# Down projection in seven block products, over six passes of eight chunks

## The edit

Chunks 0 to 47 go through the down projection in six passes of 8 chunks. In each, the product is split two by two as well: chunk i and chunk 4 + i of the pass (inner features), the two halves of 512 tokens, and two neighbouring column blocks of 512. A down group `("d", q, u, p)` is the pair of tiles p and p + 4 in the column blocks 2u and 2u + 1: seven products of 4 matmuls, with four PSUM banks, seeded and finished in the way of the gate and up groups. VectorE makes the forms of the activations (`mix_rows`, once per pass and chunk pair) and of the weights (`unit4`, `unit3`, `unit1`, `unit67`, once for four down groups). Chunks 48 to 63 stay in the plain form, at the end. All groups run in one sequence with the PSUM halves in alternation; the first gate and up group of the next pass stands ahead of each down stage. The results of the down groups hold sums of neighbouring blocks, which `settle` takes apart beside later groups. The sums of the gate and up weights now have single buffers (`wsum`, `wrow`) or are made in place, `silu` of the first half is made in PSUM, and the activations lie in slots that `slot` and `freed` give.

```diff
+def sequence():
+    out = [("g", j) for j in range(3, 8)]
+    for q in range(NPASS):                       # NPASS = 6
+        out.append(("g", 8 * q + 8))
+        out += [("d", q, u, p) for u in range(2) for p in range(4)]
+        out += [("g", j) for j in range(8 * q + 9, 8 * q + 16 if q < NPASS - 1 else 64)]
+    return out
...
+def slot(j):
+    q, i = (j // 8, j % 8) if j < 48 else (6, j - 48)
+    return i if q == 6 else q % 2 if i == 0 else i + 1
...
+    def banks_of(x):
+        return DB[0:4] if x % 2 else DB[4:8]
...
+        def d_product(bk, rows, moving, first, last_wait=None):
+            for i in range(4):
+                if i == 3 and last_wait is not None:
+                    t.wait_ge(*last_wait)
+                mm = t.matmul(bk, rows(i), moving[:, i * 512:(i + 1) * 512],
+                              start=(first and i == 0), stop=(i == 3), skip_group_check=True)
+            return mm
...
+        # m43(x), a down group: m4 ahead of m3, but for the first of a pass
+            def m3():
+                row_free(x)
+                t.wait_ge(v_u3, 2 * q + u + 1)
+                d_product(b1, lambda i: chunk(q, i, 0, p), u3.ap(), True).then_inc(p_m3, 1)
+            def m4():
+                up_free(x)
+                t.wait_ge(v_u4, 2 * q + u + 1)
+                d_product(b2, lambda i: chunk(q, 4 + i, 1, p), u4.ap(), True,
+                          (v_a, 16 * q + 16)).then_inc(p_m4, 1)
...
+        # m1(x), a down group
+            t.wait_ge(v_af, 4 * q + 4)
+            t.wait_ge(v_u1, 2 * q + u + 1)
+            t.wait_ge(v_seed, x + 1)
+            d_product(b3, lambda i: mixed(i, 0, p), u1.ap(), False).then_inc(p_m1, 1)
...
+        # m5267(x), a down group
+            d_product(b1, lambda i: chunk(q, 4 + i, 0, p), unit(q, u, 3), False).then_inc(p_m5, 1)
+            d_product(b2, lambda i: chunk(q, i, 1, p), unit(q, u, 0), False).then_inc(p_m2, 1)
+            t.wait_ge(a_c, x + 1)
+            t.wait_ge(v_u6, 2 * q + u + 1)
+            d_product(b3, lambda i: mixed(i, 1, p), unit(q, u, 1), False).then_inc(p_m6, 1)
+            t.wait_ge(v_u7, 2 * q + u + 1)
+            d_product(b4, lambda i: mixed(i, 2, p), unit(q, u, 2), False).then_inc(p_m7, 1)
...
+        for x in range(1, NX):
+            m43(x)
+            m5267(x - 1)
+            m1(x)
+        m5267(NX - 1)
...
+        def unit4(q, u):                         # unit3 likewise: u3 = part 1 - part 3
+            b = BOF["d", q, u, 0]
+            for n in (2 * b, 2 * b + 2):
+                v.wait_ge(*loaded(n))
+            if q or u:
+                v.wait_ge(p_m4, XOF["d", q if u else q - 1, 0 if u else 1, 3] + 1)
+            v.tensor_tensor(u4.ap(), part(q, u, 2), part(q, u, 0), ALU.subtract).then_inc(v_u4, 1)
+        def unit1(q, u):
+            v.wait_ge(p_m1, XOF["d", q, u, 0])
+            v.tensor_tensor(u1.ap(), part(q, u, 0), part(q, u, 3), ALU.add).then_inc(v_u1, 1)
+        def unit67(q, u):
+            v.tensor_tensor(part(q, u, 1), part(q, u, 1), part(q, u, 0), ALU.add).then_inc(v_u6, 1)
+            v.tensor_tensor(part(q, u, 2), part(q, u, 2), part(q, u, 3), ALU.add).then_inc(v_u7, 1)
...
+        def finish_d(x):
+            places = [(p, 2 * u + 1, p_m5), (p + 4, 2 * u, p_m2), (p + 4, 2 * u + 1, p_m6), (p, 2 * u, p_m7)]
+            for i, (tt, hb, made_by) in enumerate(places):
+                o = out_tm.ap()[:, tt * 2048 + hb * 512:tt * 2048 + (hb + 1) * 512]
+                v.wait_ge(made_by, x + 1)
+                if q == 0:
+                    v.tensor_copy(o, banks_of(x)[i]).then_inc(v_o, 1)
+                else:
+                    v.tensor_tensor(o, o, banks_of(x)[i], ALU.add).then_inc(v_o, 1)
...
+        for x in range(1, NX):                   # VectorE
+            if is_g(x):
+                sum1(x)
+                if x + 1 < NX and not is_g(x + 1):
+                    unit4(XS[x + 1][1], 0)
+                    unit3(XS[x + 1][1], 0)
+                seed(x)
+                sums52(x)
+                sums76(x)
+            else:
+                if p == 0: unit1(q, u)
+                if p == 3 and u == 0: unit4(q, 1)
+                seed(x)
+                if p == 0 and u == 0: unit67(q, 0)
+                if p == 3 and u == 0: unit3(q, 1)
+            if is_g(x - 1):
+                finish_g(x - 1)
+                if j < 48 and j % 8 >= 4: mix_rows(j)
+            else:
+                finish_d(x - 1)
+            if not is_g(x) and e[2] == 1 and e[3] == 0:
+                unit67(e[1], 1)
+            if is_g(x) and 50 <= e[1] < 58:
+                settle(e[1] - 50)
```

More of the change, by code:

```diff
@@ L136, with is_g, g_of, d_of @@
 NFU = len(FU)
[L137 to L140, removed]
+NPASS = 6
+def sequence():
[5 more added lines that the diff above has]
+    return out
+XS = sequence()
+NX = len(XS)
+XOF = {e: x for x, e in enumerate(XS)}
+def is_g(x):
+    return XS[x][0] == "g"
+def g_of(x):
+    return XS[x][1] - 3
+def d_of(x):
+    _, q, u, p = XS[x]
+    return 8 * q + 4 * u + p
+def slot(j):
+    q, i = (j // 8, j % 8) if j < 48 else (6, j - 48)
+    return i if q == 6 else q % 2 if i == 0 else i + 1
+def freed(j):
+    q = min(j // 8, 6) - (2 if j % 8 == 0 and j <= 48 else 1)
+    return XOF["d", q, 1, 3] + 1 if q >= 0 else 0
+BLOCKS = [("g", j) for j in range(3)]
+for _e in XS:
+    if _e[0] == "g":
+        BLOCKS.append(_e)
+    elif _e[3] == 0:
+        BLOCKS += [("d", _e[1], _e[2], 0), ("d", _e[1], _e[2], 1)]
+NB = len(BLOCKS)
+BOF = {e: b for b, e in enumerate(BLOCKS)}
 NRING = 8
-def made(n):
-    q, j = GR[n]
-    return 32 * q + 2 * j
 def _ap(t, off, dims):
@@ L210, in build_nc @@
     wpair = [A(f"wpair{i}", [128, 4096], BF16, R4 + 20480 + 8192 * i) for i in range(4)]
[L211 to L217, removed]
+    aform = A("aform", [128, 6144], BF16, R0 + 18432)
+    u4 = A("u4", [128, 2048], BF16, R4)
+    u3 = A("u3", [128, 2048], BF16, R4 + 4096)
+    u1 = A("u1", [128, 2048], BF16, R4 + 8192)
+    wsum = A("wsum", [128, 1024], BF16, R4 + 8192)
+    wrow = A("wrow", [128, 2048], BF16, R4 + 12288)
+    s2b = A("s2b", [128, 512], F32, R4 + 16384)
+    tgb = A("tgb", [128, 512], F32, R4 + 18432)
+    s1b = A("s1b", [128, 512], F32, R7)
+    silu_t = [s2b, tgb]
     bn6r = A("bn6r", [128, 192], F32, R4 + 16384)
@@ L295, in wq_used, with block_used, down_used, loaded @@
         return p_c, 8 * (h // 4 - 1) + 4 + h % 4 + 1
[L297 to L307, removed]
+    def block_used(b):
+        e = BLOCKS[b]
+        if b < 3:
+            return p_u, FU.index((b, 1)) + 1
+        return p_m7, XOF[e if e[0] == "g" else e[:3] + (3,)] + 1
+    def down_used(r):
+        hb, k = divmod(r, 4)
+        return p_w, hb * 3 + k + 1 if k < 3 else (hb + 1) * 8
+    def loaded(n):
+        return d_w[n % NRING], 16 * (n // NRING + 1)
+    def final_unit(r):
+        return 2 * NB + r
     def sync_program(q):
@@ L379, in gpsimd_program @@
             g.dma_start(out=wob[c].ap(), in_=wo[c, :, :]).then_inc(d_wo, 16)
[L381 to L385, removed]
-            else:
[L387 to L390, removed]
+        for b in range(NB):
+            e = BLOCKS[b]
+            for i in range(2):
+                n = 2 * b + i
+                if n < 4:
+                    g.wait_ge(p_y, 32)
+                elif n < NRING:
+                    g.wait_ge(p_c, 56)
+                else:
+                    g.wait_ge(*block_used(b - 4))
+                if e[0] == "g":
+                    src = wgu[2 * e[1] + i, :, :]
+                else:
+                    kk = 2 * e[1] + e[3]
+                    src = wd[16 * (kk // 4) + 4 * (2 * e[2] + i) + kk % 4, :, :]
+                g.dma_start(out=ring(n), in_=src).then_inc(d_w[n % NRING], 16)
+        for r in range(16):
+            n = final_unit(r)
+            if r < 8:
+                g.wait_ge(*block_used(NB - 4 + r // 2))
+            elif (r - 8) % 4 < 3:
+                g.wait_ge(p_w, (r - 8) // 4 * 3 + (r - 8) % 4 + 1)
+            else:
+                g.wait_ge(p_o, (r - 8) // 4 * 8 + 8)
+            g.dma_start(out=ring(n), in_=wd[48 + r, :, :]).then_inc(d_w[n % NRING], 16)
     def tensor_program(t):
@@ L554, in hidden @@
             j, ts = FU[n]
-            w = 2 * j + part
-            t.wait_ge(d_w[w], 16)
+            t.wait_ge(*loaded(2 * j + part))
             for c in range(16):
-                mm = t.matmul(FP[n % 4][part], wbf(w)[:, c * 128:(c + 1) * 128],
+                mm = t.matmul(FP[n % 4][part], ring(2 * j + part)[:, c * 128:(c + 1) * 128],
                               _ap(h2, ts * 8192 + c * 128, [[16384, 128], [2048, 4], [1, 128]]),
@@ L561, in hidden, with plain @@
             mm.then_inc(p_u if part else p_g, 1)
-        for n in range(NFU):
+        def plain(n):
             if n >= 4:
@@ L578, in tensor_program, with raw, form @@
             hidden(n, 1)
[L580 to L586, removed]
+        def raw(half, ts, c):
```

(289 more changed lines are left out.)

203 lines of the change are left out of this document (76 added, 127 removed).

## The program it belongs to

```python
def _L0_ffn_ref(h_shard, w_gate_up, w_down):      # HIDDEN 2048, INTER 8192
    gate_up = jnp.einsum('bsh,oh->bso', h_shard, w_gate_up)
    gate, up = jnp.split(gate_up, 2, axis=-1)
    h = jax.nn.silu(gate) * up
    out = jnp.einsum('bsi,hi->bsh', h, w_down)
    return out

x = L0_attn_x                                     # (4, 2048, 2048) f32
x = x + _layernorm(_L0_attn_ref(_layernorm(x), Wq, Wk, Wv, Wo))
x = x + _layernorm(_L0_ffn_ref(_layernorm(x), w_gate_up, w_down))
```

## Where the time went without the edit

| | |
|---|---|
| profiled execution, its own time | 1731.09 us |
| its span on the slowest core (core 5) | 1729.6 us |
| TensorE (PE) busy | 1688.5 us (98%), 8,088 matmuls |
| VectorE (DVE) busy | 780.3 us (45%) |
| ScalarE (ACT) busy | 510.1 us (29%) |
| granted TensorE clock, cores 0 to 7 | 0.993 to 0.999 |
| matmuls of the down projection (L655) | 2,048, from 697.3 us to the end |
| waits of PE by line, longest | L404 (attention part) 19.7 us, all others together 11.2 us |
| loads of gate, up and down weights | 192 of 512 KB, 6.3 us from issue to landing |

### Profiler output for the unedited kernel

How to read it: one execution, slowest core, us unless ns; L and a number is a source line. 1 busy time by engine, 2 the same in 40 slices (tenths; PEclk the granted TensorE clock), 3 DMA queues, 4 the chain that set the end, 5 groups by cost and what they waited for, 6 DMA issues and landing times.

```text
span 1729.6 us, 22830 instructions; the slowest of 8 cores (1727.1 to 1729.6 us)
## 1 busy us (share of the span) xinstructions
PE 1688.5 (98%) x8088; PEld 776.0 (45%) x8088; DVE 780.3 (45%) x1148; ACT 510.1 (29%) x830; POOL 123.7 (7%) x238
## 2 busy tenths in 40 slices
PE   4999999999999999999999999999999999999997
PEld 1544444444444444444444444444444444444443
DVE  4911354556674455113545421354542144554357
ACT  1632577756641222000222200022220002322014
POOL 0000110000001000000000000000000000000000
PEclk9999999999999999999999999999999999999999
DMA  8740763124395545443544544454444445454854
GB/s 227 239 74 13 116 101 64 29 47 130 116 216 98 94 77 98 76 81 63 98 88 83 97 74 79 69 97 83 89 92 80 75 72 98 77 94 85 205 149 170
DMA packets 42590, 173.64 MB, mean 100 GB/s; under 512 B 4848, under 2 KB 4976, under 8 KB 37488
## 3 DMA queue, kind: packets, MB, share of 16 engines
q0 software_dynamic: 33408, 121.65, 40.4%
q1 hardware_dynamic: 9072, 50.53, 8.7%
HBM read 277.02 MB, written 16.78 MB: 170 GB/s over the span
## 4 chain that ended last, share of the span: by engine, by line
PE 92%; DVE 4%; DMA 1%; ACT 1%; issue 1%; DVEq 0%; ACTq 0%; POOL 0%; SPq 0%; POOLq 0%
PE ps L588 43%; PE ps L655 23%; PE ps L523 5%; PE ps L512 5%; PE ps L421 3%; PE ps L412 3%; PE ps L558 2%; PE ps L489 2%; PE ps L460 2%; PE ps L427 2%; DMA xt<-x_tiles 1%; DVE out_tm L995 1%; DVE bn L708 1%; PE ps L404 1%; DMA wvb<-wv_pe 1%
## 5 line engine op out<-in xcount | busy, mean ns | idle before, releaser
L655 PE MATMUL ps<-wpair,a_sb 128*128 128x512 bf16 x2048 | 442.7, 379 | 0.0
L655 PEld LDWEIGHTS ps<-wpair,a_sb 128*128 128x128 bf16 x2048 | 200.4, 98 | 241.6
L588 PE MATMUL ps<-h,wpair 128*128 128x512 f16 x976 | 220.6, 379 | 0.0
L588 PE MATMUL ps<-h,wdif 128*128 128x512 f16 x976 | 220.6, 379 | 0.0
L588 PE MATMUL ps<-f,wpair 128*128 128x512 f16 x976 | 220.0, 379 | 0.0
L1136 ACT COPY teb<-ps 128x512 f32<-128x512 f32 x61 | 35.7, 586 | 486.2 <-PE ps L588 486.2
L962 DVE TENSOR_TENSOR out_tm<-out_tm,ps 128x512 f32<-128x512 f32 x96 | 65.5, 684 | 193.4 <-PE ps L655 193.2
L588 PEld LDWEIGHTS ps<-f,wpair 128*128 128x128 bf16 x976 | 95.5, 98 | 115.1
L588 PEld LDWEIGHTS ps<-h,wpair 128*128 128x128 bf16 x976 | 95.5, 98 | 115.2
L588 PEld LDWEIGHTS ps<-h,wdif 128*128 128x128 bf16 x976 | 95.5, 98 | 115.2
L919 DVE TENSOR_TENSOR ps<-teb,ps 128x512 f32<-128x512 f32 x61 | 42.5, 696 | 221.3 <-ACT teb L1136 221.3
(11 more groups left out here) (113 smaller groups left out, 1548.2 us busy)
## 6 DMA issues: line engine op xcount, KB each, us to landing
wpair<-wgu_pe POOLq DMA_DIRECT2D x128, 512.0 KB, 6.3
wpair<-wd_pe POOLq DMA_DIRECT2D x64, 512.0 KB, 6.3
xt<-x_tiles SPq DMA_DIRECT2D x15, 1024.0 KB, 6.7
wqr<-wq_pe POOLq DMA_DIRECT2D x16, 512.0 KB, 5.1
wob<-wo_t POOLq DMA_DIRECT2D x16, 512.0 KB, 16.1
xo<-x_tiles SPq DMA_DIRECT2D x8, 1024.0 KB, 7.3
x2s<-row SPq DMA_DIRECT2D x8, 1024.0 KB, 9.9
x2r<-x2s SPq DMA_DIRECT2D x8, 1024.0 KB, 29.3
```

What stands on the lines that cost most here:

```text
L588: mm = t.matmul(bk, weights[:, c * 128:(c + 1) * 128], moving[c], start=(first and c == 0), stop=(c == 7), skip_group_check=True)
L655: mm = t.matmul(bk, a_sb.ap()[:, ic * 1024 + tt * 128:ic * 1024 + (tt + 1) * 128], wbf(w)[:, i * 512:(i + 1) * 512], start=(ic == 0), stop ...
```

## A guess before measuring

The prediction took TensorE to bound the kernel where the change acts. From 1732.8 us it took off 41.5 us for 192 fewer matmuls and added 1.0 us for waits: 1692.3 us, range 1689 to 1702.

## Timing with the edit

The kernel now needs 2.1% less time.

The changed kernel takes 1694.54 us (median of 6 runs, 1694.17 to 1695.54), beside 1732.22 us for the kernel before. The ratio is 0.9785, with a 95% interval of 0.9771 to 0.9798. The prediction was 1692.3 us.

A forecast was written before the change was run, and what follows sets the result against it.

The forecast's parts named there:

- 41.5 us: Down projection on TensorE: six passes drop from 256 to 224 matmuls, 192 fewer at 0.2159 us each, 41.5 us saved.
- The price of one matmul: Down matmuls: 0.2159 us each, from 6.91 us between gathers of neighbouring token rows, 32 matmuls apart; not the 379 ns duration.
- VectorE's load in the down groups: Four down groups, 24.2 us of matmuls: VectorE's seeds, gathers and forms take 19.9 us, 82% busy, leaving each form time.
- its strongest way to a slower kernel: Down groups: VectorE falls behind, TensorE waits 0.95 us in each of 48, 45.6 us, giving 1736.9 us; chance of slower 0.03.
- The entry of a down stage: Last gated chunk takes VectorE 2.8 us against 3.2 us of matmuls ahead; weights loaded before use; 1 us allowed for waits.
- the mis-sized term of the waits at the entries: TensorE's waits entering and leaving down stages: 1 us allowed in all, added to the forecast time.

## Looking back

### Why the prediction was nearly right, and what it missed

**The main cause.** The kernel became 37.1 us faster because the change takes 192 matmuls of 512 columns off TensorE, which is busy without a break in this part, and each is worth its full start-to-start distance. The prediction said 41.5 us. With VectorE's order changed so that TensorE no longer waits at the entries of the down stages (an entry is the last gate and up group ahead of a down stage), the stretch from the first feed-forward matmul to the last down matmul fell from 1222.4 to 1181.3 us, 41.1 us. With four matmuls put back in each of the 48 down groups the whole gain went: the kernel took 1738.7 to 1741.2 us, 1.0046 times the time before. The new order of the groups brings nothing by itself: less its waits of 10.6 us, that kernel's stretch on its slowest core is 1222.9 us, beside the 1222.4 of the kernel before.

**The price of one matmul.** It was taken from the distance between two results of the kernel before, 6.91 us over 32 matmuls, 0.2159 us, and not from the profile's duration of 0.379 us, which would have made it 72.8 us. That step held. The Trainium skill (TensorE: Matmul & The Clock Gate, section "Wait — 56ns, not 53.3ns?") states 215.7 ns from start to start for 512 columns on the warm array; the trace agrees, with 215.9 ns at a granted clock of 0.993 to 0.999 of full speed, the level of 2.4 GHz.

**VectorE's load in the down groups.** The prediction added the durations of VectorE's steps and came to 82% busy, with room for each step; its strongest way to a slower kernel was that TensorE waits 0.95 us for VectorE in each of the 48 down groups. The forecast held: no wait of TensorE inside a down stage or on leaving one is in its list, and with the entries mended a pass of 672 matmuls took 145.06 us, where 672 times 0.2159 is 145.1. The share was too high: 35.1 of 48.4 us are busy, 72%, since neighbouring steps overlap (four gathers of 0.69 us take 2.47 us together). The share is also the wrong measure of the room. With two more sums per down group VectorE was 87% busy, not full, and the kernel still lost 11 to 12 us: 9.3 us of it because gathers (VectorE's additions of results to the output) delayed in two of the eight groups held a bank that TensorE needed, and 1.1 at the entries.

**The entry of a down stage: the step that failed.** The prediction saw that the entry is the tightest place (2.8 us of VectorE's chain against 3.2 us of matmuls ahead), and allowed 1 us in all, "and the weights of a down stage are loaded before use". They were not. VectorE makes two forms (differences of weight buffers) there, and each needs a load of the second pair of weight buffers. This pair is only released two groups ahead, so its loads are issued 11 to 12 us before TensorE's first product whose start waits for a step behind these forms. In the first pass, on the slowest core, the second of them was usable after 10.5 us, and VectorE, which works in order, stood at the form of these weights with the seed (the values put into a bank ahead of a product) and the end of the gated group behind it. TensorE waited 1.0 and 1.8 us there, and some tenths in later passes: 4.0 us shown, 5.0 with the part that the modelled ends hide, instead of 1. Two runs pin it. With the same work in another order (seed first, second form later, the in-place sums last) the kernel took 1689.8 to 1690.9 us, and no wait was left at the entries although the form could start only 10.4 us after the issue. With the order kept and an eighth of that pair loaded, it took 1690.1 us, again with no wait there.

**The sum.** 41.5 less 1.0 was forecast, 40.5 us; 37.1 was measured, and 36.8 between the two profiled executions. The difference is the mis-sized term of the waits at the entries: 41.5 less 5.0 is 36.5. Only the slowest core counts: four cores had the long first wait (1185.2 to 1186.3 us of feed-forward matmuls), four did not (1183.1 to 1183.2). That the forecast of the time, 1692.3 us, is off by 2.2 us and not by 4 is in part luck: it started from 1732.8 us, 1.2 over the median of the kernel before.

**What stays open.** Why this load lands after 10.2 to 10.6 us on four cores and after 7.7 to 7.9 on the others, and why the late ones change with the timing, was not tried. In windows of 0.25 us, the four late cores moved their first bytes 2.4 to 2.8 us after the issue, the others after 1.0 to 1.2; and VectorE's wait ended 0.8 to 2.1 us after the last bytes, against 0.4 to 0.7. The moving itself took about as long on both, 6.0 to 7.0 us. The Trainium skill (DMA: Bandwidth & Descriptors, section "Anatomy of one DMA — SWDGE (gpsimd) path") puts most of a transfer's fixed cost of about 2 us at the receipt of the last write; the 0.4 to 2.1 us from the last bytes to the end of the wait are of that order, but no run here separates the receipt from the rest.

### What to carry to other kernels

Where one engine is busy without a break, count the instructions removed and price each at the distance from one to the next, as the time between two results gives it, not at its duration in the profile. Then look at the joints of the new order: for each wait of the helping engine ask not only how long its work takes but when its input was released, and which urgent step stands behind it in the same in-order queue; put the urgent steps first. A helper's busy share over a stage does not tell its room, the largest burst between two deadlines does.

### What the runs showed of the hardware

A pair of 512 KB loads issued in the same way became usable after 7.7 to 10.6 us in the first pass, by core, and when each pass was 7 us longer, one core had it usable after 10.7 and 10.2 us in the second and third pass as well: an allowance by the median of issue to landing (6.3 us before) is too small for a load with a deadline. VectorE's steps overlap their neighbours: steps of 0.69 us start 0.60 us apart, and weight forms of 1.22 us start 1.14 us apart (598.05 and 599.19 us in the run with an eighth of the pair loaded).
